# Moving the output stores one pair back in the sync queue of a conditional FFN kernel

## The chip, the core and the metric

The kernel runs on one core of a Trainium2 chip. The metric is the device time of one execution in microseconds (us); lower is better. TensorE (PE), VectorE (DVE), ScalarE (ACT), GpSimd (POOL) and SyncE (SP) each work through an instruction list of their own and wait for one another by semaphores. SP computes nothing: it issues DMA transfers, and an instruction of SP that waits holds back everything that stands behind it.

## The reference

The input `x` has 128 batches of 64 channels by 1024 positions in fp32. Each batch picks one of 16 weight matrices of 64 by 64, then a dense 1024 by 1024 layer with int8 weights and a scale follows, a bias, and the residual:

```
W = cond_weights[itok]                         # 128 x 64 x 64
c = einsum('bct,bcd->bdt', x, W)               # 128 x 64 x 1024
y = einsum('bsi,io->bso', c, w_q * scale)      # 1024 x 1024 weights
out = x + y + bias
```

## The kernel before

The kernel swaps the two products: it first multiplies `x` by the dense weights (`g = x w`) and then applies the small matrix of the batch. Two batches make a pair of 128 rows, so there are 64 pairs, and all five engines walk through them in periods, one period per pair. The pairs 8 to 55 stand in a hardware loop whose pass holds four periods; the first eight and the last eight are written out. Of the tiles that concern us, `xq` (input, four places) and `res` (result, four places) go round by pair number modulo four (`SLOTS`), `xt` by two.

One pair `p` takes this way. The numbers are lines of the kernel before.

- **Load.** SP issues four loads of 128 KB, which fill `xq[p % 4]` (L230). It does so in its period `p - 4`, after it has waited for the transposition of pair `p - 4`, the last reader of that place.
- **Size.** ACT sums the magnitudes of the pair (L430, `sum_size`) at the end of its period `p - 5`, as soon as the four loads have landed. TensorE spreads that sum with a 128x1 matmul (L751), and DVE makes a power of two from it (L584 to L589, `find_factor`). TensorE waits for that before it goes on to the second half of its period.
- **Scale and transpose.** POOL scales the pair in place (L326) in its period `p - 4`; DVE transposes it to `xt` (L597) in its period `p - 2`; ACT rounds the high part (L411) and POOL takes the low part (L310).
- **First product.** TensorE multiplies in two halves of 512 columns (L733 the high part, L740 the low part; for the first eight pairs L721). ACT and DVE split each half of the result into a high and a low part (L444, L603).
- **Second product.** TensorE applies the small matrices (L807, `stage3`, four matmuls). ACT copies one part down (L467), DVE adds both into `res[p % 4]` (L630, `add_up`, in its period `p + 2`).
- **Bias, residual, store.** POOL adds the bias (L319) and issues a transfer that reads `x` again from DRAM and adds it to `res` while it lands (L323, `x_on_sum`, 512 KB). SP waits for that landing (`s_xadd`) and stores the place, 512 KB (L270). The next `add_up` on that place waits until the store has landed (`s_out`).

The change is in SP's `period`. SP's list is written in program order and nothing reorders it: in period `pair` there stand the loads of `pair + 4`, then the wait for the landing of `x` on pair `pair - 4`, then the store of that pair. Pairs 60 to 63 (`PLAIN` and up) take a shorter way at the end and are not stored by that line. In SP's last periods there also stand loads of `x` for pairs 60 and 61 into `res` (L239), and the stores of the last four pairs (L281 to L292).

Of the kernel before, what the change touches and what calls it, by code (L numbers as in the profile page):

```python
# [5 lines left out]
def cond_ffn_residual(  # L6
# [37 lines left out]
    NQ = P // Q  # L44
    B, C, T = x.shape
    _, S, D = cond_w.shape
    O = bias.shape[0]
    BP = P // C
# [5 lines left out]
    SLOTS = 4  # L54
# [3 lines left out]
    DMA = 16  # L58
# [6 lines left out]
    LAST = PAIRS - 1  # L65
# [3 lines left out]
    PLAIN = PAIRS - SLOTS  # L69
# [10 lines left out]
    out_pairs = out.rearrange("(n b) d o -> n (b d) o", b=BP)  # L80
    wq_tiles = w_q_words.rearrange("(g k t) o -> g t k o", g=NQ, t=Q)

    def rows(b):
        return slice(b * C, (b + 1) * C)

    def cols(h):
        return slice(h * NH, (h + 1) * NH)

    def exists(pair):

        return 0 <= pair < PAIRS if isinstance(pair, int) else True
# [5 lines left out]
    def plain(pair):  # L97
        return isinstance(pair, int) and PLAIN <= pair < PAIRS
# [11 lines left out]
    with ctx:  # L110
        def sb(name, shape, dt):
            return ctx.enter_context(nc.sbuf_tensor(name, shape, dt))
# [4 lines left out]
        def sem(name):  # L117
            return ctx.enter_context(nc.semaphore(name))
# [30 lines left out]
        res = [sb(f"res{s}", [P, O], fp32) for s in range(SLOTS)]  # L149
# [44 lines left out]
        s_xadd = [sem(f"x_added{s}") for s in range(SLOTS)]  # L194
# [8 lines left out]
        s_out = [sem(f"out_stored{s}") for s in range(SLOTS)]  # L203
# [3 lines left out]
        def rounds(eng, period, extra):  # L207


            def one(r):  # L210
                for s in range(SLOTS):
                    period(r * SLOTS + s, s, r)

            for r in range(F16 // SLOTS):
                one(r)
            with eng.Fori(F16 // SLOTS, ROUNDS - 2) as r:
                one(r)
            one(ROUNDS - 2)
            one(ROUNDS - 1)
            for s in range(extra):  # L220
                period(PAIRS + s, s, ROUNDS)

        @block.sync
        def _(sp):
            def pair_of(ap, pair):
                return ap[pair, :, :] if isinstance(pair, int) else (
                    ap[bass.ds(pair, 1), :, :].rearrange("a p t -> (a p) t"))

            def load_group(pair, s, g):
                sp.dma_start(xq[s][g * Q:(g + 1) * Q, :, :],  # L230
                             pair_of(x_pairs, pair)[:, g * TQ:(g + 1) * TQ].rearrange("(q c) t -> c q t", q=NQ)
                             ).then_inc(s_xq[s], DMA)

            def load_quarters(pair, s):
                for g in GROUPS:
                    load_group(pair, s, g)

            def load_x(pair, s):
                sp.dma_start(res[s][:, :], pair_of(x_pairs, pair)).then_inc(s_x[s], DMA)  # L239

            def load_wq(n, g):
                lo, hi = WQ_BLOCKS[n]
                sp.dma_start(wq_words[g * Q:(g + 1) * Q, lo:hi, :], wq_tiles[g, :, lo:hi, :]).then_inc(s_wq[n], DMA)

            sp.dma_start(scale_rows[0:Q, :], scale.rearrange("(a o) -> a o", a=1).to_broadcast([Q, O])
                         ).then_inc(s_scale, DMA)

            for n in range(TWO):
                for g in (2, 3):
                    load_wq(n, g)  # L250
                for g in (2, 3):
                    load_group(n, n, g)
            for g in GROUPS:
                load_wq(2, g)
            for b in range(BP):
                sp.dma_start(table[rows(b), :, :], cond_w).then_inc(s_table, DMA)
            sp.dma_start(cond_sb[:, :], cond.rearrange("(a b) -> a b", a=1)).then_inc(s_cond, DMA)
            load_quarters(2, 2)
            load_quarters(3, 3)
            sp.dma_start(bias_bc[:, :], bias.rearrange("(a o) -> a o", a=1).to_broadcast([P, O])  # L260
                         ).then_inc(s_bias, DMA)

            def period(pair, s, r):
                if exists(pair + SLOTS):
                    sp.wait_ge(s_xt, pair + 1)
                    load_quarters(pair + SLOTS, s)

                if exists(pair - SLOTS) and not plain(pair - SLOTS):
                    sp.wait_ge(s_xadd[s], DMA * r)
                    sp.dma_start(pair_of(out_pairs, pair - SLOTS), res[s][:, :]).then_inc(s_out[s], DMA)  # L270
                if isinstance(pair, int) and pair == EARLY_X:
                    for last in end_x:
                        sp.dma_start(end_x[last][:, :], x_pairs[last, :, :]).then_inc(s_x[last % SLOTS], DMA)
                if plain(pair - 1) and pair - 1 not in end_x:
                    t = (s - 1) % SLOTS
                    sp.wait_ge(s_out[t], DMA * (ROUNDS - 1))
                    load_x(pair - 1, t)
                if plain(pair - 2) and pair - 2 < LAST - 1:
                    t = (s - 2) % SLOTS
                    sp.wait_ge(s_res, pair - 2 - PLAIN + 1)  # L280
                    sp.dma_start(out_pairs[pair - 2, :, :], res[t][:, :]).then_inc(s_out[t], DMA)  # L281
                if isinstance(pair, int) and pair - 2 >= LAST - 1:

                    if pair - 2 == LAST - 1:
                        for h in range(HALVES):
                            sp.wait_ge(s_res, LAST - 1 - PLAIN + h + 1)
                            sp.dma_start(out_pairs[LAST - 1, :, cols(h)], end_x[LAST - 1][:, cols(h)]
                                         ).then_inc(s_last_out, DMA)
                    else:
                        for n, c in enumerate(END_PIECES):  # L290
                            sp.wait_ge(s_end_res, n + 1)
                            sp.dma_start(out_pairs[LAST, :, c], end_x[LAST][:, c]).then_inc(s_last_out, DMA)  # L292

            rounds(sp, period, 2)
            for s in range(SLOTS):
                sp.wait_ge(s_out[s], DMA * (ROUNDS - (s >= (LAST - 1) % SLOTS)))
            sp.wait_ge(s_last_out, DMA * (HALVES + len(END_PIECES)))
# [618 lines left out]
```

## Time and profile before

| | |
|---|---|
| median of 3 runs | 581.27 us (580.16 to 581.91) |
| profiled execution | 584.74 us, of which the span from the first to the last instruction is 583.1 us |
| mean granted TensorE clock | 0.981 |
| busy share of the span: PE, DVE, ACT, POOL | 94%, 76%, 78%, 71% |
| mean share of the DMA engines, GB/s | 7 tenths in most slices, 176 GB/s |

The busy share of PE is no measure of idle time here: matmuls overlap, and in a slow stretch each is counted longer. How regularly a step returns is read from the starts of the same instruction in the timeline.

### The profile page before, as it was taken

The page shows a single profiled execution, that of the slowest core. Times are in us where ns is not written, and L with a number is a line of the kernel's source. Part 1 is how long each engine was busy: PE and PEld are TensorE (multiplying, and loading weights), DVE is VectorE, ACT ScalarE, POOL GpSimd, SP SyncE. Part 2 cuts the span into 40 slices and gives each one's busy share as a digit, 9 for nine tenths or more (in the row PEclk, how much of TensorE's full clock was granted, in tenths as well). Part 3 has the DMA queues.
Part 4 walks back from the last instruction along what each step waited for, and adds up shares of the span by engine and source line. Part 5 has one row for each costly group of instructions (what it writes and reads, how often), then busy time and mean ns, then how long its engine had stood idle before and what let it go on. Part 6 is the DMA issues. An engine that isn't in the chain of part 4 may idle for free.

```text
span 583.1 us, 9834 instructions
## 1 busy us (share of the span) xinstructions
PE 546.2 (94%) x2387; PEld 353.8 (61%) x2387; DVE 442.6 (76%) x632; ACT 453.8 (78%) x703; POOL 414.8 (71%) x259
## 2 busy tenths in 40 slices
PE   8999989999799899989999899999997999989996
PEld 4787765666465566656656466565664656646663
DVE  7797758689485886958859588696857868579765
ACT  6988759698685986878869687896958869589774
POOL 3277668778486685867868677686876868768993
PEclk9999999999899899998999989999998999989999
DMA  8748678677766677776777867877876678795674
GB/s 235 185 110 178 163 183 186 167 193 173 201 144 167 157 164 200 173 191 176 161 193 171 189 171 154 201 174 178 187 176 160 153 186 189 162 248 148 177 158 167
DMA packets 57312, 102.75 MB, mean 176 GB/s; under 512 B 6449, under 2 KB 40498, under 8 KB 57298
## 3 DMA queue, kind: packets, MB, share of 16 engines
q1 hardware_dynamic: 47762, 70.34, 39.9%
q0 software_dynamic: 8640, 31.46, 32.2%
q10 hardware_dynamic: 896, 0.79, 0.5%
q8 instruction: 6, 0.10, 0.1%
q14 instruction: 8, 0.07, 0.1%
HBM read 69.01 MB, written 33.55 MB: 176 GB/s over the span
## 4 chain that ended last, share of the span: by engine, by line
DMA 30%; PE 20%; POOL 20%; issue 13%; ACTq 5%; SPq 4%; ACT 4%; DVE 1%; POOLq 1%; DVEq 0%
DMA res<-in_x_dram 15%; DMA xq<-in_x_dram 15%; POOL lo L310 10%; POOL res L319 9%; PE g_ps L721 8%; PE g_ps L733 5%; PE g_ps L740 5%; ACTq L414 4%; SPq L230 3%; ACT xt_hi L411 2%; PE o_ps L807 2%; POOL xq L326 2%; SPq L270 1%; PE g_ps L759 1%; ACT gg L444 1%
## 5 line engine op out<-in xcount | busy, mean ns | idle before, releaser
L603 DVE TENSOR_TENSOR gg<-g_ps,gg 64x512 fp32r<-64x512 f32 x252 | 173.4, 688 | 114.0 <-ACT gg L444 108.0
L733 PE MATMUL g_ps<-w,xt_hi 128*128 128x512 f32 x896 | 240.0, 410 | 0.0
L740 PE MATMUL g_ps<-w,lo 128*128 128x512 f16 x896 | 214.9, 390 | 0.0
L733 PEld LDWEIGHTS g_ps<-w,xt_hi 128*128 128x128 f32 x896 | 170.7, 190 | 44.4 <-issue 1.7
L444 ACT ACTIVATE gg<-g_ps 64x512 fp32r<-64x512 f32 x252 | 148.3, 589 | 51.9 <-issue 22.7
L310 POOL TENSOR_TENSOR lo<-xt,xt_hi 128x1024 f16<-128x1024 f32 x56 | 141.2, 2522 | 53.4 <-ACT xt_hi L411 53.2
L319 POOL TENSOR_TENSOR res<-res,bias_bc 128x1024 f32<-128x1024 f32 x60 | 130.2, 2170 | 35.8 <-DVE res L630 35.4
L630 DVE TENSOR_TENSOR res<-o_ps,low 64x1024 f32<-64x1024 f32 x120 | 146.6, 1222 | 8.9 <-ACT low L467 5.4
L740 PEld LDWEIGHTS g_ps<-w,lo 128*128 128x128 f16 x896 | 80.6, 99 | 104.1 <-issue 23.1
L467 ACT ACTIVATE low<-o_ps 64x1024 f32<-64x1024 f32 x124 | 125.4, 1011 | 2.8 <-PE o_ps L807 1.2
L430 ACT ACTIVATE size<-xq 128x1024 bf16<-128x1024 f32 x56 | 59.2, 1058 | 54.7 <-DMA xq<-in_x_dram 53.9
L323 POOL DMA_DIRECT2D res<-in_x_dram x60 | 53.3, 889 | 44.0 <-POOL res L319 37.5
L597 DVE STREAM_TRANSPOSE xt<-xq 128x1024 f32<-128x1024 f32 x63 | 78.4, 1244 | 1.9
L326 POOL TENSOR_SCALAR xq<-xq,factor 128x1024 f32<-128x1024 f32 x56 | 79.5, 1419 | 0.0
L807 PE MATMUL o_ps<-gg,cw 128*128 128x512 f32 x252 | 69.0, 395 | 0.1
L411 ACT ACTIVATE xt_hi<-xt 128x1024 fp32r<-128x1024 f32 x62 | 65.7, 1060 | 2.6 <-PE g_ps L721 1.1
L807 PEld LDWEIGHTS o_ps<-gg,cw 128*128 128x128 f32 x252 | 46.2, 188 | 12.6 <-issue 2.0
L721 PE MATMUL g_ps<-w,xt_hi 128*128 128x512 f32 x120 | 47.5, 396 | 0.0
L721 PE MATMUL g_ps<-w,xt_lo 128*128 128x512 f32 x120 | 47.5, 396 | 0.0
L421 ACT ACTIVATE cw<-parts,inverse 128x128 fp32r x110 | 38.2, 394 | 1.4
L751 PE MATMUL g_ps<-sums,ones 128*128 128x1 bf16 x56 | 9.5, 170 | 29.2 <-DVE gg L603 24.6
L751 PEld LDWEIGHTS g_ps<-sums,ones 128*128 128x128 bf16 x56 | 5.5, 98 | 43.4 <-issue 34.3
(58 smaller groups left out, 188.2 us busy)
## 6 DMA issues: line engine op xcount, KB each, us to landing
xq<-in_x_dram SPq DMA_DIRECT2D x252, 128.0 KB, 3.9
out_dram<-res SPq DMA_DIRECT2D x62, 512.0 KB, 2.9
res<-in_x_dram POOLq DMA_DIRECT2D x60, 512.0 KB, 7.1
wq_words<-in_x_dram SPq DMA_DIRECT2D x2, 512.0 KB, 7.8
res<-in_x_dram SPq DMA_DIRECT2D x2, 512.0 KB, 4.5
out_dram<-wq_words SPq DMA_DIRECT2D x3, 256.0 KB, 2.0
xq<-in_x_dram ACTq DMA_DIRECT2D x4, 128.0 KB, 4.0
wq_words<-in_L_ffn_w_q_dram SPq DMA_DIRECT2D x4, 128.0 KB, 4.5
```

The costliest lines, as they stand in the source:

```text
L310: nc.gpsimd.tensor_tensor(lo16[two][:, :, :], xt[two][:, :, :], xt_hi[two][:, :, :].bitcast(fp32), ALU.subtract).then_inc(s_xtlo, 1)
L319: nc.gpsimd.tensor_tensor(res[t][:, :], res[t][:, :], bias_bc[:, :], ALU.add).then_inc(s_biased, 1)
L326: nc.gpsimd.tensor_scalar(xq[s][:, :, :], xq[s][:, :, :], factor[s][:, 0:1], 1.0, ALU.mult, ALU.mult).then_inc(s_xs, 1)
L444: nc.scalar.activation(gg[two][b][rows(b), cols(h)], g_ps[two][h][rows(b), :], ACT.Copy).then_inc(s_ghi, 1)
L467: nc.scalar.activation(low[rows(b), :], o_ps[b][rows(1 - b), :], ACT.Copy).then_inc(s_low, 1)
L597: nc.vector.transpose(xt[two][:, :, :].rearrange("p j (q c) -> p q j c", c=Q), xq[s][:, :, :].rearrange("p q (j t) -> p q j t", t=Q)).then ...
L603: nc.vector.tensor_tensor(gg[two][b][rows(1 - b), cols(h)], g_ps[two][h][rows(b), :], gg[two][b][rows(b), cols(h)].bitcast(fp32), ALU.subtract
L630: nc.vector.tensor_tensor(total[rows(b), :], o_ps[b][rows(b), :], low[rows(b), :], ALU.add).then_inc(s_both, 1)
L721: last = nc.tensor.matmul(g_ps[two][h][:, :], part[two][:, k, :], w[:, k, cols(h)], start=(k == 0 and part is xt_hi), stop=(k == KT - 1 an ...
L733: last = nc.tensor.matmul(g_ps[two][h][:, :], xt_hi[two][:, k, :], w[:, k, cols(h)], start=(first and k == 0), stop=(not first and k == KT ...
L740: last = nc.tensor.matmul(g_ps[two][h][:, :], lo16[two][:, k, :], w16[:, k, cols(h)], start=(first and k == 0), stop=(not first and k == K ...
L807: return nc.tensor.matmul(o_ps[b][:, cols(h)], cw[two][b][:, :], gg[two][b][:, cols(h)], start=True, stop=True)
```

## The change

SP's store of a pair's result moves from the period four pairs later to the period five pairs later. The wait and the store are put into a helper, `store_sum`. So in each period SP has: wait for the transposition, four loads, wait for the landing of `x` on pair `pair - 5`, store of pair `pair - 5`. The last period stores two pairs, 58 and 59. No transfer and no instruction of another engine is added or taken away.

```
             def period(pair, s, r):
                 if exists(pair + SLOTS):
                     sp.wait_ge(s_xt, pair + 1)
                     load_quarters(pair + SLOTS, s)

-                if exists(pair - SLOTS) and not plain(pair - SLOTS):
-                    sp.wait_ge(s_xadd[s], DMA * r)
-                    sp.dma_start(pair_of(out_pairs, pair - SLOTS), res[s][:, :]).then_inc(s_out[s], DMA)
+
+                if exists(pair - SLOTS - 1) and not (isinstance(pair, int) and pair > LAST):
+                    store_sum(pair - SLOTS - 1, (s - 1) % SLOTS, r + (s - 1) // SLOTS)
+                if isinstance(pair, int) and pair == LAST:
+                    store_sum(PLAIN - 1, (PLAIN - 1) % SLOTS, r)
...
+            def store_sum(pair, t, r):
+                sp.wait_ge(s_xadd[t], DMA * r)
+                sp.dma_start(pair_of(out_pairs, pair), res[t][:, :]).then_inc(s_out[t], DMA)
```

The first place is the start of SP's work on pairs 4 to 7, just ahead of the loop. `xq` is the input tile, `res` the result tile; `x_added0` is the landing of `x` on place 0 of `res`, `xt_ready` the transposition.

```order
 L230 DMA xq<-in_x_dram 32x4x256 [waits xt_ready]
 L230 DMA xq<-in_x_dram 32x4x256 x3
-L270 DMA out_dram<-res 128x1024 [waits x_added0]
 L230 DMA xq<-in_x_dram 32x4x256 [waits xt_ready]
 L230 DMA xq<-in_x_dram 32x4x256 x3
-L270 DMA out_dram<-res 128x1024 [waits x_added1]
+L265 DMA out_dram<-res 128x1024 [waits x_added0]
 L230 DMA xq<-in_x_dram 32x4x256 [waits xt_ready]
 L230 DMA xq<-in_x_dram 32x4x256 x3
-L270 DMA out_dram<-res 128x1024 [waits x_added2]
+L265 DMA out_dram<-res 128x1024 [waits x_added1]
```

Each store now stands behind one more set of four loads; behind the same loads there now stands a wait for a transfer that was issued one pair earlier. In the loop it is the same, place by place: where a store of place 0 stood, one of place 3 stands.

The second place is SP's end, from the loads of pair 63 on. `out_stored` is the landing of a store, `result_ready` POOL's last addition on pairs 60 to 62.

```order
 L230 DMA xq<-in_x_dram 32x4x256 x3
-L270 DMA out_dram<-res 128x1024 [waits x_added3]
-L270 DMA out_dram<-res 128x1024 [waits x_added0]
-L270 DMA out_dram<-res 128x1024 [waits x_added1]
+L265 DMA out_dram<-res 128x1024 [waits x_added2]
+L265 DMA out_dram<-res 128x1024 [waits x_added3]
+L265 DMA out_dram<-res 128x1024 [waits x_added0]
 L239 DMA res<-in_x_dram 128x1024 [waits out_stored0]
-L270 DMA out_dram<-res 128x1024 [waits x_added2]
+L265 DMA out_dram<-res 128x1024 [waits x_added1]
 L239 DMA res<-in_x_dram 128x1024 [waits out_stored1]
```

The loads of `x` into places 0 and 1 now stand directly behind the store that frees the place. Behind these rows the stores of pairs 58 and 59 (places 2 and 3) now stand behind the store of pair 60, which waits for POOL; before, only that of pair 59 did.

## Rows read from the trace of the kernel before

**Rows 1.** SP's own waits: who waited for what, us in total, times, longest

```profile
SPq L270 <- DMA res<-in_x_dram: 348.2, 58, 9.0
```

**Rows 2.** Waits of the engines, the one row on ACT's size

```profile
ACT size L430 <- DMA xq<-in_x_dram: 53.9, 25, 4.4
```

**Rows 3.** Timeline of TensorE: start, length, line, operation, count, idle before it

```profile
167.62 1.07 PE L807 MATMUL o_ps<-gg,cw 128*128 128x512 f32 x4
175.76 1.07 PE L807 MATMUL o_ps<-gg,cw 128*128 128x512 f32 x4
191.60 0.17 PE L751 MATMUL g_ps<-sums,ones 128*128 128x1 bf16 x1 [3.02 <-DVE gg L603]
196.98 1.09 PE L807 MATMUL o_ps<-gg,cw 128*128 128x512 f32 x4
```

**Rows 4.** Chain that ended last, one pass of the loop: start, length, what

```profile
168.42 7.09 DMA res<-in_x_dram
...
178.33 7.12 DMA xq<-in_x_dram
...
187.10 1.87 ACTq L414
...
205.91 7.74 DMA res<-in_x_dram
```

**Rows 5.** Timeline of TensorE, its second product in head and near the loop's end

```profile
54.52 1.16 PE L807 MATMUL o_ps<-gg,cw 128*128 128x512 f32 x4
63.03 1.16 PE L807 MATMUL o_ps<-gg,cw 128*128 128x512 f32 x4
72.85 1.16 PE L807 MATMUL o_ps<-gg,cw 128*128 128x512 f32 x4
86.60 1.09 PE L807 MATMUL o_ps<-gg,cw 128*128 128x512 f32 x4
...
518.04 1.07 PE L807 MATMUL o_ps<-gg,cw 128*128 128x512 f32 x4
```

**Rows 6.** Timeline of VectorE in the same pass

```profile
163.03 2.48 DVE L630 TENSOR_TENSOR res<-o_ps,low 64x1024 f32<-64x1024 f32 x2
169.89 1.25 DVE L597 STREAM_TRANSPOSE xt<-xq 128x1024 f32<-128x1024 f32 x1
```

**Rows 7.** Timeline of SyncE's DMA issues in the same pass

```profile
176.67 1.98 SPq L230 DMA_DIRECT2D xq<-in_x_dram  x4
```

**Rows 8.** Landing of L323 (whole span), then of L230 from 155, then from 176 us

```profile
DMA to landing us min/median/max: 5.2/7.1/8.4
...
DMA to landing us min/median/max: 2.7/2.8/2.8
...
DMA to landing us min/median/max: 3.9/6.9/7.1
```

**Rows 9.** Timeline of ScalarE in the same pass

```profile
180.83 1.19 ACT L444 ACTIVATE gg<-g_ps 64x512 fp32r<-64x512 f32 x2
185.47 1.06 ACT L430 ACTIVATE size<-xq 128x1024 bf16<-128x1024 f32 x1 [3.46 <-DMA xq<-in_x_dram]
...
189.33 1.21 ACT L444 ACTIVATE gg<-g_ps 64x512 fp32r<-64x512 f32 x2 [2.70 <-PE g_ps L740]
...
195.40 1.06 ACT L430 ACTIVATE size<-xq 128x1024 bf16<-128x1024 f32 x1
```

**Rows 10.** L414 (the batch's table number) from 194 to 198 us: ns, first and last start

```profile
L414 ACTq TENSOR_LOAD <-cond_sb x2: 274/525/776, 193.8 to 194.9; - x2
```

**Rows 11.** Windows: us, busy of PE, PEld, DVE, ACT, POOL, PEclk, DMA share, GB/s

```profile
98.00:491.28 393.28, 370.25 (x1630) 233.81 (x1628) 299.91 (x441) 312.04 (x485) 288.05 (x177) 0.98 0.74 176
...
179.00:180.00 1.00, 1.00 (x6) 0.48 (x5) 0.97 (x2) 0.97 (x2) 1.00 (x1) 1.00 0.47 75
```

**Rows 12.** Timeline of SyncE near the end

```profile
567.22 0.33 SPq L281 DMA_DIRECT2D out_dram<-res  x1
567.59 0.43 SPq L270 DMA_DIRECT2D out_dram<-res  x1
```

## The prediction

> **What bounds the kernel now.** I read the waits first, then TensorE's timeline, then the chain. SP's own waits show one entry that dwarfs the rest: the store at L270 waits 348.2 us in total, 58 times, for the landing of `x` on `res` [rows 1]. By itself that costs nothing, since SP computes nothing; what counts is what stands behind it, which is the next pair's four loads. So the second place to look is who waits for those loads: ACT's size sum, 53.9 us in 25 waits [rows 2].
>
> TensorE's timeline tells what that is worth. The same group of instructions, the second product, starts at 167.62 and again at 175.76, a step of 8.14 us without a wait. Once in every pass of four pairs comes a long step: from 183.89 (175.76 and one more quick step) to 196.98 are 13.09 us, and in it TensorE stands 3.02 us before the matmul that spreads the size, L751 [rows 3].
>
> The chain of waits shows that these steps close a circle: the landing of `x` from 168.42 (7.09 us) releases the store, behind it the loads land after 178.33 + 7.12 = 185.45, then ACT sums the size and reads the table number (L414), and some pieces on ACT and POOL and one quick pair later the next adding transfer starts, at 205.91 [rows 4]. The circle is 205.91 - 168.42 = 37.49 us long here, for four pairs that TensorE could do in 4 x 8.135 = 32.5. So the pace is set not by an engine but by this circle, and its link from "x has landed" to "loads issued" is only an order in SP's list.
>
> **What the stalls cost in all.** Pairs 8 to 56 of TensorE's second product start between 86.60 and 518.04 [rows 5]: 48 steps in 431.44 us, of which 48 x 8.135 = 390.5 would be needed; 40.9 us are lost. In the head, a step of the first eight pairs takes 63.03 - 54.52 = 8.51; the next one takes 9.82, so 1.3 us are lost. From 72.85 to 86.60 are 13.75 us; there the second half of an old period and a new one meet, which I put at 12.0 us (half of the 8.51 less the second product's 0.95, 3.8; one whole quick step, 8.14; an estimate from the same rows): 1.7 lost. Together 43.9 us.
>
> **The change part by part.** Nothing is added or removed in work: the same 60 stores by that line, 252 loads and 60 adding transfers. Three things move.
>
> *The loads come earlier.* They now wait for the transposition alone. In the pass read above it runs from 169.89 to 171.14 [rows 6]; the loads that it frees were issued from 176.67 [rows 7], 5.5 us later. Four issues take 1.98 us, so the last goes out at about 173.1. A load lands 2.8 us after its issue when nothing else runs, and up to 7.1 us when an adding transfer runs beside it [rows 8]. So the four have landed between 175.9 and 180.2. ACT can reach the size of that pair when it has done L444 at 180.83 + 1.19 = 182.02; it began at 185.47 after 3.46 us of waiting [rows 9]. At either bound the loads are there 1.8 to 6 us early. So the wait of 53.9 us goes, and with it the circle. I take the whole 43.9 us.
>
> *The store comes later.* SP reaches it after its loads, near 173.3, and waits for a landing of `x` issued one pair earlier; by the rows, a transfer issued at 168.42 lands by 176.8 at the latest (8.4 us, the maximum) [rows 4, 8]. SP's next loads are free at 171.14 + 8.14 = 179.28. SP is therefore done 2 us early even in the worst case and holds nothing back. SP will still show a wait of some us per pair, which covers nothing.
>
> *The place in `res` is freed later.* The sum that lands and is stored here was written by DVE at 163.03 [rows 6]; the same place is written again four pairs later, at 163.03 + 32.5 = 195.5. A store issued at 176.8, with as long a landing as the slowest row here, 8.4 us, is done at 185.2. Ten us remain.
>
> *The tail.* The stores of pairs 58 and 59 now stand behind that of pair 60, which waited for POOL until 567.22; before, one store followed it, at 567.59 [rows 12]. Three stores instead of two then run together, ahead of the last pieces. Nothing waits for those two but the end of the program, some 14 us later. Bounds: 0, or one more transfer of 512 KB in front of the last pieces, some 3 us (2.8 is the landing of an uncrowded load of a quarter of that). I take 0, since the last pieces stand behind pair 61's result anyway. Into `res` places 0 and 1, the loads of `x` come earlier.
>
> *What limits afterwards.* TensorE, at 8.13 us a pair: its 40.9 us fall only if the others keep that step. They did so in each pass for three steps in a row [rows 3]. For small leftovers (the two extra loads of `x` at pair 56, quick steps that are not quite 8.135) I give back 2 us; the bounds are 0 and the cases below.
>
> **Sum.** 584.74 - 43.9 + 2 = 542.8 for an execution with a profile. The profiled execution is 3.47 us above the median, so the median should come to 539.4; **I predict 539.5 us**.
>
> **What speaks against it.** The accumulating transfer and the loads share the DMA engines: between 179 and 180 us, with both in flight, only 75 GB/s moved [rows 11], and the loads that landed 2.8 us after issue when alone needed 6.9 at the median [rows 8]. If loads always had to wait out the adding transfer beside them, they would land 2.8 us after its end, in the pass above by 168.42 + 8.4 + 2.8 = 179.6. That is still before 182.02; the point from which it decides is an adding transfer of 10.8 us, and then it is rival 1. The Trainium skill, DMA: Bandwidth & Descriptors, section Queues, rings and completion order, has a rule that speaks for this: each DMA engine goes round its queues packet by packet, so loads issued earlier run beside the adding transfer instead of behind it. The trace agrees in that the loads crawl while both run; by the rule the sum would become that of rival 1 where the adding transfer stretches beyond that point, which no row here reaches.
>
> **Rivals.**
>
> 1. *The transfers become the bound.* The DMA share is 0.74 over 44 pairs in 393.28 us [rows 11], that is 6.6 us of 8.94 a pair, and would be 81% at 8.135. Against it: there is room of 1.5 us a pair. For it: from the first load's issue at 176.67 to the last landing at 185.45, with store, loads and adding transfer in flight together, are 8.8 us [rows 4, 7]. If a step can't be shorter than that, 48 x (8.8 - 8.135) = 32 us come back: 571. Half of it, 555, if they meet in every second pair.
>
> 2. *ACT's reading of the table numbers becomes the stall.* In the pass above, behind the late size, L414 takes 1.87 us and ACT stands 2.70 us before L444 [rows 4, 9]. If that is a fixed cost of the loop's return, 12 passes x 2.70 = 32 us stay at most: 571; with TensorE's slack taken off, perhaps half, 555. Against it: one pair later the same two readings run at 193.8 and 194.9, before the size at 195.40 even starts [rows 10, 9]. ACT's queue runs ahead when the size doesn't wait, so the readings hide.
>
> 3. *The change doesn't do what it says.* If the circle closed over another link (POOL's issue of `x` waiting for DVE's factor, say), all would stay near 580. Against it: the chain names the store's wait, and the transposition is done 5.5 us before the loads go out.
>
> 4. *Slower.* The later store holds DVE: `add_up` waits for the place in `res`, and with it TensorE's next second product. It begins to cost from the point at which the store lands after 195.5 in the pass above, 27 us after `x` was issued; today both together need at most 8.4 for `x` and a store's landing behind. To end slower than before it must cost more than 43.9 / 48 = 0.9 us a pair, so the store would have to be about 11 us later than I reckon. At 1 us more than that a pair, 48 us, the time would be 587 or above.
>
> **How the numbers follow.** My forecast (534 to 550) gets 0.78; rival 1 0.09 and rival 2 0.06, both spread from 548 to 571; rival 3 0.04; rival 4 0.03. A difference of 0.3%, 1.7 us, is about what a measurement here can tell from no change, the three runs being 1.75 us apart. So faster 0.95, the same 0.02, slower 0.03. The range goes from 534 (nothing given back, and the head or the tail gain a little too) to 556, which takes in the milder halves of rivals 1 and 2; what it leaves out is close to 0.18.
>
> **What would show it.** In the changed kernel the wait of ACT's size for `xq` should fall from 53.9 us to a few; TensorE's second product should return every 8.13 us through the whole loop, with no step of 12 to 14; SP's store should still wait, for less long; the chain should lie on TensorE. I am wrong if ACT still waits for `xq` (rival 1: with longer landings), if ACT stands before L444 at each return of the loop (rival 2), or if DVE's `add_up` waits for a store (rival 4).

## Result, and the profile after

| | before | changed |
|---|---|---|
| median | 580.71 us (4 runs, 575.99 to 581.91) | 541.26 us (4 runs, 540.93 to 541.36) |
| ratio | | 0.9334, 95% interval 0.9281 to 0.9386 |
| span of the profiled execution | 583.1 us | 539.7 us |

The forecast was 539.5 us, range 534 to 556. A ratio here leaves out runs that lie over 1.5% above the fastest of their kernel, so that of `wait_ahead` below rests on two of its four.

SP's own waits in the changed kernel, and then ACT's, DVE's and POOL's longest:

```profile
SPq L230 <- DVE xt L603: 256.9, 58, 9.5
SPq L265 <- DMA res<-in_x_dram: 68.5, 57, 9.0
```

```profile
DVE gg L609 <- ACT gg L450: 63.5, 60, 2.8
ACT gg L450 <- PE g_ps L739: 53.0, 54, 2.1
POOL res L325 <- DVE res L636: 45.3, 50, 1.1
```

ACT's size on the page (busy us, mean ns; behind the last bar its idle time in all):

```profile
L436 ACT ACTIVATE size<-xq 128x1024 bf16<-128x1024 f32 x56 | 59.2, 1057 | 1.4
```

SP's wait has moved, not gone: what was 348.2 us at the store [rows 1] is now 256.9 us at the loads, for the transposition. SP stands there because it is ahead. The gain rests on the row of ACT's size: it names no releaser any more, and of the 53.9 us that it waited for `xq` [rows 2] nothing is left. ACT now waits for TensorE.

TensorE's timeline, the second product in two periods next to each other in the middle, and in TensorE's periods 8 and 56 (first and last row):

```profile
84.27 1.07 PE L813 MATMUL o_ps<-gg,cw 128*128 128x512 f32 x4
...
190.00 1.07 PE L813 MATMUL o_ps<-gg,cw 128*128 128x512 f32 x4
...
194.53 0.17 PE L757 MATMUL g_ps<-sums,ones 128*128 128x1 bf16 x1
...
198.14 1.07 PE L813 MATMUL o_ps<-gg,cw 128*128 128x512 f32 x4
...
474.67 1.07 PE L813 MATMUL o_ps<-gg,cw 128*128 128x512 f32 x4
```

The spreading matmul L757 has no idle time before it (3.02 us before [rows 3]). From 84.27 to 474.67 are 48 steps in 390.40 us, 8.133 each; before, the same steps took 431.44 [rows 5]. The page's chain says the same in one line, first of before, then of the changed kernel:

```profile
DMA 30%; PE 20%; POOL 20%; issue 13%; ACTq 5%; SPq 4%; ACT 4%; DVE 1%; POOLq 1%; DVEq 0%
...
PE 97%; DMA 1%; DVE 0%; ACT 0%; SPq 0%; DVEq 0%; issue 0%
```

One pass of the transfers. First SP's issues, then ACT's size sums, then the landings of the adding transfer (whole span, us min, median, max) and of the loads (90 to 460 us):

```profile
193.71 2.00 SPq L230 DMA_DIRECT2D xq<-in_x_dram  x4
196.66 0.37 SPq L265 DMA_DIRECT2D out_dram<-res  x1
201.83 1.94 SPq L230 DMA_DIRECT2D xq<-in_x_dram  x4
```

```profile
196.29 1.06 ACT L436 ACTIVATE size<-xq 128x1024 bf16<-128x1024 f32 x1
...
204.43 1.06 ACT L436 ACTIVATE size<-xq 128x1024 bf16<-128x1024 f32 x1
```

```profile
DMA to landing us min/median/max: 5.2/5.6/8.7
```

```profile
DMA to landing us min/median/max: 3.0/3.3/3.9
```

The four loads issued from 193.71 belong to the size that begins at 204.43. The last is issued at about 195.4 and lands some 3.2 us later, near 198.6, so 5.8 us early. Over the whole loop the median of this cover is 5.8 us too (start of each size less the last landing of its four loads). And the transfers have become faster without any work of theirs taken away: the adding transfer lands after 5.6 us at the median instead of 7.1 [rows 8], and four loads take 4.9 us from the first issue to the last landing instead of 7.8 (medians over pairs 12 to 59). They still meet, but for less time: 2.7 of the loads' 4.9 us run beside an adding transfer, where it was 6.1 of 7.8.

The stretch of the loop in a window, columns as in [rows 11]:

```profile
84.00:474.67 390.67, 390.67 (x1778) 252.94 (x1777) 328.30 (x484) 340.78 (x530) 314.80 (x193) 1.00 0.82 196
```

### The profile page after: what moved, and what is told of

Read it like the earlier page. It is cut to its first block, busy times and chain, and to the rows that moved or that the text cites. A ratio compares the mean times of both kernels' runs of the same rounds, so it can differ in the third digit from the quotient of the medians.

```text
span 539.7 us, 9846 instructions
## 1 busy us (share of the span) xinstructions
PE 531.7 (99%) x2387; PEld 351.6 (65%) x2387; DVE 442.9 (82%) x632; ACT 453.6 (84%) x703; POOL 414.1 (77%) x259
## 4 chain that ended last, share of the span: by engine, by line
PE 97%; DMA 1%; DVE 0%; ACT 0%; SPq 0%; DVEq 0%; issue 0%
PE g_ps L739 39%; PE g_ps L746 36%; PE o_ps L813 11%; PE g_ps L727 10%; PE g_ps L765 1%; DMA wq_words<-in_L_ffn_w_q_dram 1%; DVE w L624 0%; PE g_ps L839 0%; ACT w L455 0%; DVEq L110 0%; ACT xt_hi L463 0%; SPq L243 0%; SPq L245 0%; PE g_ps L757 0%; DVE wq_words L676 0%
## 5 line engine op out<-in xcount | busy, mean ns | idle before, releaser
L609 DVE TENSOR_TENSOR gg<-g_ps,gg 64x512 fp32r<-64x512 f32 x252 | 173.7, 689 | 69.5 <-ACT gg L450 63.5
L746 PE MATMUL g_ps<-w,lo 128*128 128x512 f16 x896 | 204.6, 379 | 0.0
L739 PEld LDWEIGHTS g_ps<-w,xt_hi 128*128 128x128 f32 x896 | 168.5, 188 | 42.6
L746 PEld LDWEIGHTS g_ps<-w,lo 128*128 128x128 f16 x896 | 79.1, 97 | 102.1 <-issue 15.8
L316 POOL TENSOR_TENSOR lo<-xt,xt_hi 128x1024 f16<-128x1024 f32 x56 | 143.0, 2554 | 0.3 <-ACT xt_hi L417 0.3
L310 POOL TENSOR_TENSOR xt_lo<-xt,xt_hi 128x1024 fp32r<-128x1024 f32 x6 | 15.0, 2496 | 16.9 <-ACT xt_hi L417 16.9
L727 PEld LDWEIGHTS g_ps<-w,xt_hi 128*128 128x128 f32 x120 | 22.5, 188 | 5.9 <-issue 0.6
```

The lines of the kernel that those rows point to most:

```text
L316: nc.gpsimd.tensor_tensor(lo16[two][:, :, :], xt[two][:, :, :], xt_hi[two][:, :, :].bitcast(fp32), ALU.subtract).then_inc(s_xtlo, 1)
L609: nc.vector.tensor_tensor(gg[two][b][rows(1 - b), cols(h)], g_ps[two][h][rows(b), :], gg[two][b][rows(b), cols(h)].bitcast(fp32), ALU.subtract
L727: last = nc.tensor.matmul(g_ps[two][h][:, :], part[two][:, k, :], w[:, k, cols(h)], start=(k == 0 and part is xt_hi), stop=(k == KT - 1 an ...
L739: last = nc.tensor.matmul(g_ps[two][h][:, :], xt_hi[two][:, k, :], w[:, k, cols(h)], start=(first and k == 0), stop=(not first and k == KT ...
L746: last = nc.tensor.matmul(g_ps[two][h][:, :], lo16[two][:, k, :], w16[:, k, cols(h)], start=(first and k == 0), stop=(not first and k == K ...
```

## Experiments

Every kernel was timed in rounds with the kernel before; a ratio is to that, with its 95% interval. The kernel before itself swings, with medians of 583.7, 584.9 and 576.0 us in the three groups, so I compare mostly the absolute times of the new kernels, which agree within some tenths where TensorE sets the pace.

**The wait alone, ahead of the loads.** Two kernels that differ only in the place of one small store and its wait. In both the store is cut into the first 32 columns, which wait for the landing of `x`, and the rest, which stays behind the loads.

```
+            def early_part(pair, t, r):
+                sp.wait_ge(s_xadd[t], DMA * r)
+                store_sum(pair, t, slice(0, EARLY))
...
+                if stored:
+                    early_part(pair - SLOTS - 1, (s - 1) % SLOTS, r + (s - 1) // SLOTS)
                 if exists(pair + SLOTS):
                     sp.wait_ge(s_xt, pair + 1)
                     load_quarters(pair + SLOTS, s)
+                if stored:
+                    store_sum(pair - SLOTS - 1, (s - 1) % SLOTS, slice(EARLY, O))
```

The control, both pieces behind the loads:

> The changed order, with each store cut in two: the first 32 columns (16 KB) and the rest, both behind the loads. A control for the next kernel. My theory (the circle over the wait in SP's list): nothing on TensorE's path changes, 541 to 544 us. Rival (the gain came from fewer or better placed transfers): the small pieces cost, 545 us or more.

Measured: 541.17 us, ratio 0.9286 (0.9233 to 0.9338). Cutting the store costs nothing.

The small piece and its wait ahead of the loads:

> As the control, but the wait for the landing of x and the small piece of 16 KB stand ahead of the loads; the rest of the store, 97% of its bytes, stays behind them. My theory: the wait alone closes the circle again, shorter than before by about 1.3 us of store data that no longer runs ahead of the loads: 12 passes of 34.4 instead of 32.5 us, about 564 us (552 to 578), with ACT waiting for xq again. Rival (it was the store's 512 KB ahead of the loads that cost, by contention): 541 to 546 us.

Measured: 561.14, 562.62, 570.99 and 575.31 us, median 566.81; the ratio, 0.9641 (0.9552 to 0.973), goes by the first two, 561.9 in the mean. Waits of ACT, and SP's own, in the execution of 562.62 us:

```profile
ACT size L442 <- DMA xq<-in_x_dram: 47.1, 17, 3.8
```

```profile
SPq L265 <- DMA res<-in_x_dram: 293.4, 58, 8.2
```

So of the 39.5 us of the result 20.6 come back by the two lower runs, 25.6 by the median of all four, with the wait and 3% of the store's bytes: at least half. In the profiled execution 15.6 us of it lie in the loop (406.04 instead of 390.40 us), and 5.3 in the one step ahead of it, 17.27 instead of 11.95 us, between these two second products:

```profile
72.52 1.18 PE L819 MATMUL o_ps<-gg,cw 128*128 128x512 f32 x4
...
89.79 1.09 PE L819 MATMUL o_ps<-gg,cw 128*128 128x512 f32 x4
```

The other 14 to 19 us I put down to the store's data that ran ahead of the loads: here the four loads take 6.4 us at the median, 1.3 less than before, and 12 passes of 1.3 are 16 us. That fits, but no run moves the data without the wait, so it isn't shown.

**Shorter links in the circle of the kernel before.** The adding transfer over fewer columns; for pairs 0 to 59 the rest of the residual is left out.

```
-                nc.gpsimd.dma_start(res[t][:, :], pair_of(x_pairs, pair), accum_op=ALU.add).then_inc(s_xadd[t], DMA)
+                nc.gpsimd.dma_start(res[t][:, 0:NH], pair_of(x_pairs, pair)[:, 0:NH], accum_op=ALU.add
+                                    ).then_inc(s_xadd[t], DMA)
```

> The kernel before, but the adding transfer carries only the first 512 columns of x, so half of the residual is left out for pairs 0 to 59. My theory: the landing of x is one link of a circle that sets the pace of four pairs; shorter by about 2 us, the circle goes from 35.75 to 33.7 us against TensorE's 32.5, so 12 x 1.2 = 14 us remain over 541: about 555 us (545 to 562). Rival (a fixed cost at each return of the loop): 570 us or more.

Measured: 540.67 us, ratio 0.9275 (0.9223 to 0.9328). I expected 555 and was wrong: the circle disappeared altogether. SP's order is that of before, and SP waits nearly as long for the landing (348.2 us before); ACT's wait for `xq` is gone all the same. SP's wait, and the landing of the adding transfer:

```profile
SPq L270 <- DMA res<-in_x_dram: 314.2, 59, 8.0
```

```profile
DMA to landing us min/median/max: 3.6/3.8/5.8
```

I had counted 2 us for the shorter landing. It fell by 3.2 (7.1 to 3.8), and the loads, of which nothing was taken away, fell from 7.8 to 4.9 us as well: they now met the next adding transfer for 1.5 us at the median instead of 6.1. Two further sizes, 768 and 896 columns, test this:

> The kernel before, with the adding transfer over the first 768 columns of x (a quarter of the residual left out for pairs 0 to 59). With half of x the landing fell from 7.06 to 3.84 us and the loads' own time from 7.76 to 4.87, so both links shrank and the circle fell below TensorE's 32.5 us. My theory, with half of each fall: 35.75 - 1.6 - 1.4 = 32.7 us for four pairs, hardly above TensorE: 541 to 546 us. Rival (the gain with half of x is a matter of fewer bytes, in proportion): about 562 us, half-way.

Measured: 546.0 us (543.66 to 548.34), ratio 0.9467 (0.9398 to 0.9537).

> The same with 896 columns. My theory, with a quarter of each fall: 35.75 - 0.8 - 0.7 = 34.2 us, 12 passes of 1.7 us over TensorE and some 3 us of the head: about 564 us (555 to 572). Rival (in proportion to the bytes): about 573 us. Rival (any relief lets the loads slip past the adding transfer, and the circle opens at once): 541 to 546 us.

Measured: 567.04 us (561.56 to 569.62), ratio 0.9797 (0.9699 to 0.9896). So with 512, 768, 896 and 1024 columns the time is 541, 546, 567 and some 580: flat, then steep, as a circle that grows past TensorE's pace, and not in proportion to the bytes. The links are not as I halved them, though: with 768 columns the landing fell to 4.6 us, not 5.4, and the loads to 4.95, not 6.3; most steps of its profiled execution are 8.13 us, and the loss lies in a few at the start of the loop and one just behind its end. With 896 the links are 6.5 and 7.3 us, nearly those of before.

**Without the table reading.** Pairs 8 to 62 take table 0, so the choice of the table is left out for them.

```
-                return [act.value_load(cond_sb[0:1, bass.ds(pair * BP + b, 1)], min_val=0, max_val=S - 1)
-                        for b in range(BP)]
+                return [0 for b in range(BP)]
...
```

> The kernel before, but pairs 8 to 62 take table 0 without reading their number, so the choice of the table is left out for them. My theory: the reading stands in the same circle, behind the late size; without it ACT's 2.70 us before L444 shrink by about 2 us a pass, 12 x 2 = 24: about 557 us (550 to 566), with ACT's wait for xq still there. Rival (the reading is hidden or only TensorE counts): 577 us or more. Rival (the reading was the whole stall): 541 to 545 us.

Measured: 568.42 us (564.31 to 572.76), ratio 0.9754 (0.9668 to 0.984). ACT's waits for `xq` grew:

```profile
ACT size L429 <- DMA xq<-in_x_dram: 75.9, 35, 4.5
```

The reading is a link of the circle, not the whole stall: without it the time falls by some 15 us, 15 / 12 = 1.3 a pass, and ACT's waits for the loads are more, not fewer. My 2 us came from one long pass. The row over all passes of the kernel before would have said it, 22.7 us in 19 waits, 1.2 each (it shows no releaser; that these are the readings is my reading of the pass in [rows 4]):

```profile
ACT gg L444 <- issue: 22.7, 19, 3.0
```

What goes with the reading are the longest steps: TensorE's longest in the loop is 10.4 us here, where before six took 12.2 to 14.4.

**How early must the loads be?** The changed kernel, with the loads of pair 12 and later held back by one more wait, for DVE's L609 (`late_half`: its first half in the same period; `late_step`: its second half, with `GP` in place of the last `BP`).

```
                     sp.wait_ge(s_xt, pair + 1)
+                    if scaled(pair):
+                        sp.wait_ge(s_glo, GP * (pair - 2) + BP)
                     load_quarters(pair + SLOTS, s)
```

> The changed kernel, but from pair 12 on the loads also wait for DVE's first half of L609 after the transposition, about 3.9 us later. My theory: in the changed kernel the loads land 5.8 us before ACT's size begins, so 3.9 us are covered: 541 to 543 us. Rival (the loads must stand directly behind the transposition to gain): 3.9 us a pass or more come back, 550 us or above.

Measured: 541.11 us, ratio 0.9269 (0.9192 to 0.9345). The cover falls to 1.8 us at the median and every step of the loop but one stays at 8.13. The adding transfer lands after 7.2 us at the median here, as late as before, and it costs nothing, since no load waits for it. (A store runs beside it for 6.5 us, where in the changed kernel it is 0.7.)

> The same, but the loads wait for DVE's second half of L609, about 6.9 us after the transposition, where the next adding transfer runs too. My theory: this is past the 5.8 us of cover, and the loads beside the adding transfer take 7 us instead of 5; a step gets 1 to 3 us longer for 48 steps: 590 to 690 us, ACT waiting for xq in every pair. Rival (size is not needed that early, the next cover is TensorE's own wait): under 560 us.

Measured: 589.64 us (588.87 to 591.25), ratio 1.0107 (1.0021 to 1.0193). ACT's wait, and two steps of TensorE:

```profile
ACT size L438 <- DMA xq<-in_x_dram: 84.0, 52, 3.1
```

```profile
293.57 1.16 PE L815 MATMUL o_ps<-gg,cw 128*128 128x512 f32 x4
303.57 1.09 PE L815 MATMUL o_ps<-gg,cw 128*128 128x512 f32 x4
311.74 1.17 PE L815 MATMUL o_ps<-gg,cw 128*128 128x512 f32 x4
```

Every second step is long (10.00, then 8.17), and ACT waits 52 times. The price lies just under the range of 590 to 690. The loads took 5.4 us at the median and not the 7 that I had set, with some 3 us of it beside an adding transfer; that this made the price small is argued.

**How late may the store be?** The stores six and seven pairs back; the last periods catch up so that pairs 56 to 59 are stored as in the kernel before.

```
+                if exists(pair - BACK) and not (isinstance(pair, int) and pair >= PLAIN):
+                    store_sum(pair - BACK, (s - BACK) % SLOTS, r + 1 + (s - BACK) // SLOTS)
```

> The changed kernel with the stores six pairs back instead of five. My theory: a place in res is stored about 11 us before DVE writes it again, so nothing moves: 540.5 to 542.5 us. Rival (the later the store, the more it costs DVE): 545 us or more.

Measured: 541.03 us, ratio 0.9266 (0.919 to 0.9343).

> Stores seven pairs back. My theory: in the loop about 3 us of room remain, so its steps stay at 8.13 us; in the head, where DVE adds one pair earlier, the place comes free too late for pairs 4 and 5, up to 5 us each: 541 to 553 us, all of it ahead of 90 us. Rival (the room is already gone): a wait of DVE's addition in every step, 560 us or more.

Measured: 548.18 us (547.25 to 549.33), ratio 0.9395 (0.9315 to 0.9475). DVE's additions in the head, pairs 4 and 5:

```profile
61.44 2.48 DVE L640 TENSOR_TENSOR res<-o_ps,low 64x1024 f32<-64x1024 f32 x2 [4.33 <-DMA out_dram<-res]
...
73.99 2.48 DVE L640 TENSOR_TENSOR res<-o_ps,low 64x1024 f32<-64x1024 f32 x2 [5.48 <-DMA out_dram<-res]
```

All steps of the loop stay at 8.13 us; the loss lies in these two waits (4.33 and 5.48 us), and TensorE's steps there are 11.27 and 12.55 us where the changed kernel has 8.52 and 8.86, 6.4 us more. So the mechanism of my rival 4 exists, two pairs beyond the change.

No version here is clearly below the changed kernel: it and four others lie between 540.7 and 541.3 us, where TensorE's steps in the loop are 8.13 us; the lowest of them leaves out half of the residual.

## Why the prediction was right

- **The circle as the bound, and the link that is only an order.** Shown by the pair of kernels around the wait, 541.17 against 561.14 to 575.31 us, and by the steps of 8.133 us; `late_step` brings the loss back by late loads alone. The wait accounts for at least half of the gain. The rest, which I put down to the store's data ahead of the loads, is no part of the prediction's working and wasn't tested by itself.
- **43.9 us from the stalls.** Measured in the profiled executions: 431.44 - 390.40 = 41.0 us in the loop (40.9 forecast), 9.82 - 8.86 = 1.0 in the step of the head (1.3), 13.75 - 11.95 = 1.8 in the mixed step (1.7; I had estimated 12.0 for it). Together 43.8. One step of the head, 8.86 instead of 8.51 us, is still long; I didn't look for its cause.
- **One pass was read for all.** What the prediction calls pairs 8 to 56 are TensorE's periods; the products are those of pairs 7 to 55. Its long step of 13.09 us is one of the long half: of the twelve in the loop six take 12.2 to 14.4 us, six 9.2 to 9.8. Three quick steps did not follow in each pass either: in five of the twelve the next two took 8.2 to 8.4. The mean pass is 431.44 / 12 = 36.0 us, not 37.49. The sum didn't suffer, since it took all 48 steps together.
- **Not all of the loss was waiting.** In the long step of [rows 3], TensorE's work behind L751 took 5.38 us to the next second product, where a quick step has 3.61, without a gap (the power of two that it waits for there is that of the pair before, ready since 183.65 us): TensorE ran at half of its clock there, granted 0.50 (1.2 GHz) for 3.41 us, after it had stood 3.02 us. The same eight matmuls in a quick step and here, the window (columns as in [rows 11]), and the chain in it:

```profile
172.18 1.89 PE L740 MATMUL g_ps<-w,lo 128*128 128x512 f16 x8
...
191.74 3.56 PE L740 MATMUL g_ps<-w,lo 128*128 128x512 f16 x8
```

```profile
191.71:195.12 3.41, 3.41 (x10) 1.37 (x9) 3.35 (x3) 3.34 (x6) 2.35 (x1) 0.50 0.85 255
```

```profile
191.78 2.34 POOL lo L310
```

This happens in each of the six longest steps and takes about 10 of the 41.0 us. In five of the six the chain lies on POOL meanwhile, so that the circle would probably have held TensorE up anyway; it fits with this that in `late_step` the 48 steps take 433.54 us with the granted clock at 1.00 in all of them. In the changed kernel the clock stays at 1.00 until 536.8 us. What the slow stretches cost by themselves was not tested.

- **Loads early enough.** The forecast for the cover was 1.8 to 6 us; it is 5.8. I took both bounds of the landing as possible, and the short one came: the last load lands 3.2 us after its issue, and in the pass above 2.1 us after the adding transfer beside it. The slow bound would have done as well: `late_half` runs on 1.8 us.
- **SP's later store.** It waits, 68.5 us in total, and holds nothing: issued at 196.66, with the next loads at 201.83. My longest landing of `x`, 8.4 us, was once exceeded (8.7), without effect.
- **The place in `res`.** The room that I reckoned is there: one pair later still costs nothing.
- **The tail.** From the second product in TensorE's period 56 to the end are 583.1 - 518.0 = 65.1 us before and 539.7 - 474.7 = 65.0 after, so the bunched stores cost 0, as taken.
- **Rival 1**, the transfers as the bound: the DMA share came to 0.82 (81% forecast) and in the loop nobody but SP waits for a transfer. **Rival 2**, the table reading: it is hidden, and no step at a return of the loop is longer. **Rivals 3 and 4** fell with the steps.
- **What was mis-sized** are two terms of the last sum that partly cancelled, so that the closeness is in part luck. I gave back 2 us for leftovers and measured 0.35. And I took off 3.47 us because the profiled execution of before lay that far above its median; the changed kernel's profiled execution (541.36) lies on its median. The distance fits the swing of the kernel before, from 575.19 to 586.94 us over all the runs that the ratios use, where the changed kernel stays within 0.43 us; a cost of profiling doesn't show in the changed kernel. 584.74 - 43.9 + 0.35 = 541.2 would have been the better sum.

## What to carry to other kernels

Where a queue's list holds a wait for a slow transfer ahead of the loads of a later tile, look for a circle: follow the chain from one such transfer to the next and set its length against what the busiest engine needs for as many tiles. If the circle is longer, swap the two, and price the swap as the sum of the long steps, after checking that the moved transfer has room until its buffer is written again. A kernel whose runs swing by one per cent, while its engines' work is fixed, may be paced by transfers in such a circle: here before, `before_x896` and `wait_ahead` swung by that much or more and the kernels at TensorE's pace by under 0.2%, but `late_step`, which its loads pace, by 0.4%.

## What the runs showed of the hardware

- An adding transfer of 512 KB and four loads of 128 KB lengthen each other the longer they run side by side: 7.1 and 7.8 us at the median in the order of before, where they share 6.1 us of the loads' time, 5.6 and 4.9 in the changed one, where they share 2.7, although more bytes per second move there (190 GB/s over the span against 176). With half the adding transfer the loads, themselves unchanged, went from 7.8 to 4.9. The Trainium skill, DMA: Bandwidth & Descriptors, section Queues, rings and completion order, says that the engines take turns between queues by packets; the rows agree with that as far as loads slow down beside another queue, and don't show the turns themselves.
- The circle seems to feed itself: it brings the loads to where the next adding transfer runs, and that keeps both long. It fits with this that a quarter less of the adding transfer ended nearly all of the loss; by itself it wasn't tested.
- Reading a number from SBUF on ACT (L414 before, L420 after) took 0.28 us at the median, but up to 1.88 us before and up to 0.95 after: 37 of the 110 readings took over 0.6 us before, four after. I didn't test what made them slow.

```profile
L414 ACTq TENSOR_LOAD <-cond_sb x110: 272/287/1883, 78.8 to 557.0; - x110
...
L420 ACTq TENSOR_LOAD <-cond_sb x110: 272/276/954, 75.4 to 513.1; - x110
```
